# Block Toeplitz convolution: the lower left quarter of each head's matrix by three block products, with block differences made on VectorE

## The diff under test

For the 15 pairs, the lower left quarter (outputs 2 and 3 from inputs 0 and 1, T2 x0 + T1 x1 and T3 x0 + T2 x1) is computed as S = T2 (x0 + x1), S + (T1 - T2) x1 and S + (T3 - T2) x0. GpSimd adds x0 + x1 for each tile; VectorE makes T1 - T2 (into `t12`) and T3 - T2 (in place in `g`) two pairs ahead; TensorE puts S in half a bank of `ps_h` or `ps_r`; ScalarE copies it to `both`; VectorE adds it to outputs 2 and 3 in PSUM, and then selects. The last two heads stay as they were.

```diff
--- before.py
+++ after.py
@@ -26,6 +26,7 @@
 FAR = -3.0e38
 WARM = 15
 SLOTS = 8
+AHEAD = 2
 HALF = P // 2
 SPREAD = 16
 FALL = P // SPREAD
@@ -109,6 +110,9 @@
         warm = sb("warm", [1, 1])
         zeros = sb("zeros", [H, P])
         g = sb("g", [P, SLOTS, 2, L])
+        t12 = sb("t12", [P, SLOTS, 2, P])
+        x01 = sb("x01", [P, H, B])
+        both = sb("both", [P, 2, 2 * B])
 
         bank = [pb(f"bank{i}") for i in range(KB)]
         ps_h, ps_r, cv0, cv1 = pb("ps_h"), pb("ps_r"), pb("cv0"), pb("cv1")
@@ -130,6 +134,8 @@
             sem(n) for n in ("s_dve", "s_x_lo", "s_w_lo", "s_a_lo", "s_b_lo", "s_ids_f", "s_dt", "s_lg", "s_dm",
                              "s_gates", "s_hg", "s_hg_lo"))
         s_dec_in, s_turns, s_lr, s_ksb, s_sel = (sem(n) for n in ("s_dec_in", "s_turns", "s_lr", "s_ksb", "s_sel"))
+        s_x01, s_t12, s_t32, s_shared, s_both, s_joined = (
+            sem(n) for n in ("s_x01", "s_t12", "s_t32", "s_shared", "s_both", "s_joined"))
         s_logit, s_h, s_used, s_lgt, s_gt, s_sum, s_k, s_conv = (
             sem(n) for n in ("s_logit", "s_h", "s_used", "s_lgt", "s_gt", "s_sum", "s_k", "s_conv"))
 
@@ -140,6 +146,7 @@
         UNITS = [(2 * q, 2, (cv0, cv1)[q % 2], 0, KB) for q in range(H // 2 - 1)]
         UNITS += [(H - 2, 1, cv1, 0, KB), (H - 1, 1, ps_r, KB // 2, KB), (H - 1, 1, bank[0], 0, KB // 2)]
         PER_TILE = ROWS // 2
+        FAST = H // 2 - 1
 
         def units_of(t):
 
@@ -289,6 +296,16 @@
             step(G.tensor_tensor(theta[:, :, 1], lo, e0, ALU.add))
             G.memset(warm[:], 0.0).then_inc(s_theta, 1)
 
+            def first_blocks_added(t):
+
+                pool.wait_ge(s_x1, KB * t + 2)
+                G.tensor_tensor(x01[:, ROWS * t:ROWS * (t + 1)], x1(t)[:, :, 0], x1(t)[:, :, 1], ALU.add)\
+                 .then_inc(s_x01, 1)
+
+            for t in range(TILES - 1):
+                first_blocks_added(t)
+            first_blocks_added(TILES - 1)
+
         @block.scalar
         def _(act):
             S = nc.scalar
@@ -361,6 +378,13 @@
                 if n:
                     act.wait_ge(s_lr, n)
                 S.activation(cs[:], turns[:], ACT.Sin, scale=TWO_PI).then_inc(s_cs, 1)
+
+            def shared_product(n):
+
+                act.wait_ge(s_shared, n + 1)
+                if n >= 2:
+                    act.wait_ge(s_joined, n - 1)
+                S.activation(both[:, n % 2], (ps_h, ps_r)[n % 2][:, 0:2 * B], ACT.Copy).then_inc(s_both, 1)
 
             for k in range(KB):
                 if k:
@@ -401,6 +425,8 @@
             decays(1)
             rotations(1)
             first_layer(3)
+            for n in range(FAST):
+                shared_product(n)
 
         @block.vector
         def _(dve):
@@ -527,15 +553,42 @@
                 V.tensor_tensor(ksb[:, n], ps_k[:, 0:PER_COL * HOP].rearrange("p (j b) -> p j b", b=HOP),
                                 d_first[:, n], ALU.add).then_inc(s_ksb, 1)
 
+            def block_differences(q):
+
+                dve.wait_ge(s_g[q % SLOTS], 32 * (q // SLOTS + 1))
+                if q >= SLOTS:
+                    dve.wait_ge(s_conv, q - SLOTS + 1)
+                V.tensor_tensor(t12[:, q % SLOTS], g[:, q % SLOTS, :, P:2 * P], g[:, q % SLOTS, :, 2 * P:3 * P],
+                                ALU.subtract).then_inc(s_t12, 1)
+
+            def last_difference(q):
+
+                dve.wait_ge(s_g[q % SLOTS], 32 * (q // SLOTS + 1))
+                t3 = g[:, q % SLOTS, :, 3 * P:4 * P]
+                V.tensor_tensor(t3, t3, g[:, q % SLOTS, :, 2 * P:3 * P], ALU.subtract).then_inc(s_t32, 1)
+
+            def differences(q):
+
+                if q < FAST:
+                    block_differences(q)
+                    last_difference(q)
+
             def selected(t):
 
                 for n in units_of(t):
                     h0, nh, ps, o0, o1 = UNITS[n]
                     dve.wait_ge(s_conv, n + 1)
+                    if n < FAST:
+                        dve.wait_ge(s_both, n + 1)
+                        low = ps[:].rearrange("p (h o b) -> p h o b", h=2, o=KB)[:, :, 2:KB]
+                        p_ = both[:, n % 2].rearrange("p (h b) -> p h b", b=B)[:, :, None].to_broadcast([P, 2, 2, B])
+                        V.tensor_tensor(low, low, p_, ALU.add).then_inc(s_joined, 1)
+                        dve.wait_ge(s_joined, n + 1)
                     m_ = mask[:, o0:o1].rearrange("p k b -> p (k b)")[:, None].to_broadcast([P, nh, (o1 - o0) * B])
                     o = x1(t)[:, h0 % ROWS:h0 % ROWS + nh, o0:o1].rearrange("p h k b -> p h (k b)")
                     c = ps[:].rearrange("p (h f) -> p h f", h=2)[:, 0:nh, o0 * B:o1 * B]
                     V.copy_predicated(o, m_, c).then_inc(s_sel, 1)
+                    differences(n + AHEAD)
 
             dve.wait_ge(s_x0[0], 16)
             V.tensor_copy(x_hi[:, 0, 0], x[:, 0, 0]).then_inc(s_x_hi, 1)
@@ -624,6 +677,8 @@
             gated_low(3)
             factors(1)
             kernels(1, ps_h)
+            for q in range(AHEAD):
+                differences(q)
             selected(0)
             selected(1)
             selected(2)
@@ -726,9 +781,44 @@
                                         start=True, stop=True)
                 last.then_inc(s_k, 1)
 
+            def fast_pair(t, n):
+
+                slot, acc = n % SLOTS, UNITS[n][2][:].rearrange("p (h o b) -> p h o b", h=2, o=KB)
+                shared = (ps_h, ps_r)[n % 2]
+                if n >= 2:
+                    pe.wait_ge(s_both, n - 1)
+                elif n == 0:
+                    pe.wait_ge(s_ksb, 2)
+                else:
+                    pe.wait_ge(s_gt_s, TILES)
+                for i in range(2):
+                    for c0 in (0, HALF):
+                        last = T.matmul(shared[c0:c0 + HALF, B * i:B * (i + 1)],
+                                        g[:, slot, i, 2 * P + c0:2 * P + c0 + HALF], x01[:, 2 * n + i],
+                                        start=True, stop=True)
+                last.then_inc(s_shared, 1)
+                for i in range(2):
+                    xh = x1(t)[:, (2 * n + i) % ROWS]
+                    for c0 in (0, HALF):
+                        T.matmul(acc[c0:c0 + HALF, i], g[:, slot, i, c0:c0 + HALF], xh, start=True, stop=False)
+                    for c0 in (0, HALF):
+                        T.matmul(acc[c0:c0 + HALF, i, 1:KB:2], g[:, slot, i, P + c0:P + c0 + HALF], xh[:, 0:KB:2],
+                                 start=False, stop=False)
+                    if i == 0:
+                        pe.wait_ge(s_t12, n + 1)
+                        pe.wait_ge(s_t32, n + 1)
+                    for c0 in (0, HALF):
+                        T.matmul(acc[c0:c0 + HALF, i, 2], t12[:, slot, i, c0:c0 + HALF], xh[:, 1],
+                                 start=False, stop=False)
+                    for c0 in (0, HALF):
+                        last = T.matmul(acc[c0:c0 + HALF, i, 3], g[:, slot, i, 3 * P + c0:3 * P + c0 + HALF],
+                                        xh[:, 0], start=False, stop=True)
+                last.then_inc(s_conv, 1)
+
             def convolve(t):
 
                 pe.wait_ge(s_x1, KB * (t + 1))
+                pe.wait_ge(s_x01, t + 1)
                 if t == 0:
                     pe.wait_ge(s_lg, 2)
                     pe.wait_ge(s_ksb, 1)
@@ -738,6 +828,9 @@
                         pe.wait_ge(s_sel, n - 1)
                     q = h0 // 2
                     pe.wait_ge(s_g[q % SLOTS], 32 * (q // SLOTS + 1))
+                    if n < FAST:
+                        fast_pair(t, n)
+                        continue
                     acc = ps[:].rearrange("p (h o b) -> p h o b", h=2, o=KB)
                     for i in range(nh):
                         h = h0 + i
```

## What the kernel has to compute

```python
x = x + base + SCALING * lora_out             # a linear layer with gated low-rank experts, B=64, H=32, L=512
K = kernel of L taps per head h               # from log_dt, C, A
y = irfft(rfft(x, 2*L) * rfft(K, 2*L))[..., :L] + x * D[:, None]    # causal convolution along L
y = y * (arange(L) < length[:, None])
x = x + y
```

## Baseline

| | |
|---|---|
| time, median of 3 (lowest, highest) | 121.47 us (121.25, 121.65) |
| profiled execution, its own time | 121.19 us |
| its span | 118.8 us |
| TensorE busy | 114.1 us, 96% |
| VectorE busy | 66.8 us, 56% |
| ScalarE, GpSimd busy | 37.7 us, 16.4 us |
| granted TensorE clock | 1.0 of full |
| DMA | 20.20 MB |

### One profiled run, no edit

The page is one execution under the profiler, slowest core; times in us unless marked ns, Lnnn a source line. Parts: engine busy times, 40 slices in busy tenths (PEclk is TensorE's granted clock), DMA queues, the critical chain, the costliest instruction groups (busy, mean ns, idle before and its releaser), DMA issues.

```text
span 118.8 us, 2570 instructions
## 1 busy us (share of the span) xinstructions
PE 114.1 (96%) x1050; PEld 94.3 (79%) x1050; DVE 66.8 (56%) x168; ACT 37.7 (32%) x62; POOL 16.4 (14%) x55
## 2 busy tenths in 40 slices
PE   4999999999999989999999999999999999999991
PEld 4988788888888868888788888877888888888880
DVE  0086837898988899949599823400332432422442
ACT  5063803532933228990227096034000000000000
POOL 4124000300688860000000000000000000000000
DMA  2899997000000000000005599992628999999424
GB/s 71 198 351 277 416 427 303 9 6 3 0 0 0 0 0 6 3 0 0 2 9 221 152 237 342 314 308 75 226 86 237 308 350 347 328 371 366 183 106 161
DMA packets 10699, 20.20 MB, mean 170 GB/s; under 512 B 2176, under 2 KB 2976, under 8 KB 10272
## 3 DMA queue, kind: packets, MB, share of 16 engines
q1 hardware_dynamic: 10544, 19.98, 51.2%
q10 hardware_dynamic: 144, 0.07, 0.2%
HBM read 15.76 MB, written 5.59 MB: 180 GB/s over the span
## 4 chain that ended last, share of the span: by engine, by line
PE 79%; DVE 15%; issue 2%; ACT 1%; POOL 1%; DVEq 0%; POOLq 0%
PE cv L747 29%; PE bank L698 6%; PE bank L700 6%; PE bank L701 6%; PE cv L754 5%; PE bank L685 3%; PE bank L688 3%; PE bank L691 3%; PE bank L712 3%; PE bank L714 2%; PE bank L713 2%; PE ps_h L659 2%; PE ps_h L662 2%; DVE tmp L426 2%; PE ps_h L665 2%
## 5 line engine op out<-in xcount | busy, mean ns | idle before, releaser
L747 PE MATMUL cv<-x,g 128*64 128x256 f32 (+1 forms) x496 | 34.1, 300 | 0.0
L747 PEld LDWEIGHTS cv<-x,g 128*64 128x64 f32 x496 | 28.3, 137 | 6.0 <-ACT x L348 0.4
L538 DVE COPY_PREDICATED x<-mask,cv 128x512 f32<-128x512 int32 (+1 forms) x16 | 11.5, 721 | 25.6 <-PE cv L747 25.6
L698 PE MATMUL bank<-x_hi,w_hi 128*128 128x512 f32 x48 | 19.0, 396 | 0.0
L701 PE MATMUL bank<-x_lo,w_hi 128*128 128x512 f32 x48 | 18.7, 390 | 0.0
L700 PE MATMUL bank<-x_hi,w_lo 128*128 128x512 f32 x48 | 18.7, 389 | 0.0
L348 ACT ACTIVATE x<-bank 128x512 f32<-128x512 f32 x16 | 9.6, 599 | 16.9 <-PE bank L714 15.7
L433 DVE TENSOR_TENSOR x_lo<-x,x_hi 128x512 fp32r<-128x512 f32 x16 | 10.5, 688 | 1.6 <-ACT x_hi L301 1.6
L701 PEld LDWEIGHTS bank<-x_lo,w_hi 128*128 128x128 f32 x48 | 9.0, 188 | 1.9
L698 PEld LDWEIGHTS bank<-x_hi,w_hi 128*128 128x128 f32 x48 | 9.0, 188 | 1.8
L700 PEld LDWEIGHTS bank<-x_hi,w_lo 128*128 128x128 f32 x48 | 9.0, 188 | 1.8
(11 more groups left out here) (167 smaller groups left out, 136.3 us busy)
## 6 DMA issues: line engine op xcount, KB each, us to landing
g<-shifts SPq DMA_DIRECT2D x32, 256.0 KB, 5.5
y<-x SPq DMA_DIRECT2D x15, 256.0 KB, 5.5
x<-xt SPq DMA_DIRECT2D x3, 1024.0 KB, 9.6
shifts<-kpad SPq DMA_DIRECT2D x2, 640.0 KB, 3.9
w_f<-wt SPq DMA_DIRECT2D x4, 256.0 KB, 5.8
x<-xt SPq DMA_DIRECT2D x4, 256.0 KB, 6.1
a_f<-at SPq DMA_DIRECT2D x1, 256.0 KB, 7.1
b_f<-bt SPq DMA_DIRECT2D x1, 256.0 KB, 4.8
```

What stands on the lines that cost most here:

```text
L538: V.copy_predicated(o, m_, c).then_inc(s_sel, 1)
L698: T.matmul(bank[o][:], w_hi[:, k, P * o:P * (o + 1)], x_hi[:, t % 2, k], start=(k == 0), stop=False)
L747: last = T.matmul(acc[c0:c0 + HALF, i, lo:o1], g[:, q % SLOTS, h % 2, P * d + c0:P * d + c0 + HALF], x1(t)[:, h % ROWS, lo - d:o1 - d], st ...
```

## Timing with the edit

Change in run time: -2.4%.

| | before | after |
|---|---|---|
| time, median of 7 (lowest, highest) | 121.25 us (120.98, 121.82) | 119.01 us (118.29, 122.24) |
| ratio, 95% interval | | 0.9757 (0.9723 to 0.9791) |
| second comparison, median of 13 and 4 | 121.63 us | 119.70 us (118.87, 120.36) |
| its ratio, 95% interval | | 0.9826 (0.9755 to 0.9897) |

The change makes the kernel faster by 1.9 to 2.2 us by the medians. Three of the seven executions of the changed kernel (121.36, 122.12 and 122.24 us), each over 1.5% above its fastest, are left out of the ratio but not of the median.

A forecast was written before the change was run, and what follows sets the result against it. TensorE was taken to bound the convolution, with VectorE coming level and possibly setting the pace at 2.03 us a pair. 121.47 - 2.3 (15 pairs) + 0.2 (end) = 119.4 us, range 118.3 to 121.5.

The forecast's parts named there:

- TensorE's term: Convolution: a pair streams 1152 columns at 1.71 ns, 1.97 us, plus about 0.1 us for short passes: 1.97 to 2.07 us.
- The forecast's upper bound: Convolution, TensorE's 64-column passes: 31.6 ns for one, from the logits' short passes, where one may take 27.
- VectorE's term: Convolution: two differences and one addition at 425 ns each beside a 739 ns selection, 1.9 to 2.1 us a pair.
- The end: End of the convolution: bank ps_r is released later by the addition, about 0.2 us; final store stays as it is.
- The loads: Toeplitz blocks, last load issued at 102.6 us: differences want theirs two pairs earlier; little room but should hold, nothing charged.
- The sum: Whole kernel: 121.47 - 2.3 + 0.2 = 119.4 us, range 118.3 to 121.5.
- the gain of the pairs: Convolution: 2.03 us taken for a pair, so 15 x 0.155 = 2.3 us saved.

## Afterwards

### Why the prediction was right

**The main cause.** TensorE is the limit of the convolution, and its time follows the columns streamed. A pair of heads streams 1152 columns instead of 1280 and takes 2.00 us instead of 2.18 us, although it has 40 passes instead of 32. With those 128 columns put back into each pair, and every other engine's work and the number of passes as in the changed kernel, the pair took 2.20 us and the kernel 122.12 us, beside 121.63 us before and 119.70 us after. 15 pairs at 0.183 us are 2.7 us. The kernel went from 121.25 to 119.01 us, ratio 0.9757 (0.9723 to 0.9791), where 119.4 us (118.3 to 121.5) had been forecast.

**TensorE's term.** The prediction took 1.71 ns for each column and up to 0.1 us for the many short passes: 1.97 to 2.07 us. This was right: a pair took 2.00 us. At 1.71 ns 1152 columns are 1.97 us, and the 24 short passes cost a little more than their columns: four passes of 256 columns took 0.43 us, which makes 0.11 us for four of 64 columns, and the chain of waits shows 0.11 to 0.12 us for them, 29 ns a pass. The forecast's upper bound was 31.6 ns, from another group of short passes of the kernel before.

**VectorE's term.** Two differences, the addition and the selection were said to take 1.9 to 2.1 us, level with TensorE and possibly the pace, so that 2.03 us was taken for a pair. The size was too high. VectorE's stream takes 1.84 us from the addition to the end of the last difference, and then it waits 0.16 us for TensorE, which alone sets the pace. With all its added work taken out the pair stayed at 2.00 us. The step that failed was to charge each difference 425 ns: it shows 0.41 us, but the next one starts 0.33 us after it. Since two instructions without a wait between them overlap, the cost in a stream is the distance of their starts and not the duration shown. With a third difference in each pair VectorE needed 2.09 us, and held TensorE up once its lead of two pairs was used up; less the 0.33 us of that difference, its work for a pair is 1.76 us.

The Trainium skill, "VectorE: DVE Perf Modes", section on the trn2 errata, gives (N + 151) / 0.96 ns for an add of two fp32 tensors with N elements in each partition; an estimate from it is 424 ns at N = 256. The trace agrees on one such instruction, 0.41 to 0.43 us, and the 0.33 us between the starts of two of them is what counted here.

**The end.** The last bank is released later by the addition, said to cost 0.2 us. This term was too small: from the end of the last pair to the start of the last selection it is 2.20 us before and 2.62 to 2.63 us after, so 0.43 us. The wait of the half head (0.20 us) was put in, but not that its products take longer after a wait: 0.99 us instead of 0.77 us. With VectorE's differences and additions left out the end was 2.20 us again, though the last pair itself then took 0.18 us more, which is not explained. By the program the half head waits for the selection of the last pair, which is in another bank, and not for `ps_r` itself; whether a narrower wait would save the 0.20 us was not run.

**The loads.** The forecast saw that the differences read each block two pairs earlier than TensorE did before; it said that this "leaves little room but should hold", and charged nothing. That was wrong, and this is the step of the prediction that failed outright. In the profile of the changed kernel VectorE waited 1.7 us for the blocks of pair 10 (counted from 0) and later ones, and the 14 pairs between the first and the last end took 29.13 us instead of 28.00 us. In the other execution with a trace, of 122.12 us, it waited 3.7 us and they took 30.66 us. Without the loads of pairs 8 to 15 they took 28.00 us and the kernel 118.86 us, 0.84 us less than the changed kernel beside it (119.70 us). With the same loads issued three pairs further ahead of the stores, at the same traffic, the one trace shows no wait of VectorE for a block, and the kernel took 118.86 us. The DMA engines were full in both (a share of 0.97 to 1.05 in the changed kernel and 1.03 here), so in these traces the blocks were late because stores went out before them, and not because all the traffic did not fit. How often they are late in executions without a trace is open.

**The sum.** 15 pairs give 2.74 us and the end takes 0.43 us, which leaves a gain of 2.3 us where no block is late; late blocks took 1.13 us of it in one trace and 2.66 us in the other. The times of the changed kernel fall into two groups: six executions of 118.3 to 119.1 us and five of 120.3 to 122.2 us, both with a trace among the five. Four executions without the late loads took 118.4 to 119.2 us. This suggests that the six had few late blocks or none, which is not shown. The median of 119.01 us is one of the six, and its 2.2 us of gain are near the 2.3 us. That the forecast of 2.1 us came out so well was luck in part: it had the gain of the pairs 0.44 us too low, the cost of the end 0.23 us too low and that of late blocks at nothing, and the median fell on an execution that seems not to pay for them.

Up to 0.5 us is not attributed: without the late loads the kernel was 2.8 us below the 121.63 us of before, where 2.3 us are explained. The 15 products of TensorE at the start, whose results nobody reads, take 5.45 us in the trace of before and 5.79 to 6.52 us in the seven others, without a change in them. This varies by as much as is open, but for before there is one trace only, so that it stays a guess. Where the traces are compared from the first product of the linear layer on, they close: 118.8 - 7.10 = 111.7 us before, and 117.4 - 7.98 = 109.4 us without the late loads, 2.3 us less, as 2.74 - 0.43.

### What to carry to other kernels

Fewer streamed columns pay on a float32 TensorE stage even at a price of a quarter more passes, as long as the passes keep to the columns' pace; here 10% fewer columns took 8.4% off a pair's time. Before work is put on an engine with idle time, add up the distances of starts, not the durations, and then look at what the new work reads and how much sooner: here the engine had room, and the loads it reads earlier did not. A queue that issues loads behind stores decides when they land. Putting three pairs of loads ahead of the stores cost little: from the start of the last selection to the end of the span it took 2.8 us, and 2.5 us in the changed kernel.

### What the runs showed of the hardware that was not expected

GpSimd's addition of x0 + x1 and VectorE's operations with two inputs in SBUF held each other up. The subtraction for `x_lo` takes 683 ns as a rule, at most 733 ns in the kernel before, and up to 1785 ns in the changed one, where GpSimd's additions run beside it (duration ns min/median/max, first and last start):

```profile
L433 DVE TENSOR_TENSOR x_lo<-x,x_hi x16: 678/683/733, 6.7 to 60.7; 128x512 fp32r<-128x512 f32 x16
```

```profile
L459 DVE TENSOR_TENSOR x_lo<-x,x_hi x16: 677/684/1785, 6.5 to 61.7; 128x512 fp32r<-128x512 f32 x16
```

GpSimd's own instruction, in its timeline in the changed kernel, took 2.25 us beside VectorE's work and 1.28 us where VectorE was idle:

```profile
64.01 2.25 POOL L302 TENSOR_TENSOR x<-x 128x512 f32<-128x512 f32 x1 [15.33 <-ACT x L365]
81.42 1.28 POOL L302 TENSOR_TENSOR x<-x 128x512 f32<-128x512 f32 x1 [15.17 <-ACT x L365]
```

The Trainium skill, "SBUF — State Buffer", section "SBUF: two separate sides", has the two engines share one pair of ports under an exclusive lock, held for a whole instruction, when VectorE reads two SBUF inputs and GpSimd reads SBUF. The trace agrees: VectorE's longest `x_lo` is longer by 1.1 us, which is no more than an addition of GpSimd (1.28 us alone). No run leaves out GpSimd's additions alone. The delay fell in stretches where TensorE sets the time and cost at most 0.1 us: from the first product of the linear layer to the start of the convolution it is 81.18 - 7.10 = 74.08 us before and 82.15 - 7.98 = 74.17 us in the changed kernel without the late loads.
